# Two graph layers over 32 batches: row vectors by DMA instead of TensorE transposes, a recut turn order, and similarity kernels spread over three engines

**Profile.** One profiled execution on the slowest core, in us unless ns is written; L12 is line 12 of the kernel. 1 busy time (PEld: TensorE's weight loads), 2 busy tenths in 40 slices (PEclk: granted clock), 3 DMA queues, 4 the chain that ended last, 5 costly groups with the idle time before them and its releaser, 6 DMA issues.

```text
span 1126.0 us, 21132 instructions
## 1 busy us (share of the span) xinstructions
PE 1113.2 (99%) x7440; PEld 1009.8 (90%) x7440; DVE 897.1 (80%) x2732; ACT 610.3 (54%) x1182; POOL 79.5 (7%) x107
## 2 busy tenths in 40 slices
PE   8999999999999999999999999999999999999997
PEld 5899999989999989999989999989999989999986
DVE  4777888777888777888777888777888777889765
ACT  4655556555555555555555555555555555555641
POOL 0000000000000000000000000000000000000000
PEclk9999999999999999999999999999999999999999
DMA  5001000111000110000110100111100111100001
GB/s 205 20 20 38 24 25 28 37 37 37 28 24 23 37 37 37 33 23 19 37 37 37 37 19 19 37 37 37 37 19 19 37 37 37 37 19 20 20 20 38
DMA packets 20771, 38.54 MB, mean 34 GB/s; under 512 B 1808, under 2 KB 2320, under 8 KB 20752
## 3 DMA queue, kind: packets, MB, share of 16 engines
q1 hardware_dynamic: 20752, 38.28, 9.7%
HBM read 21.50 MB, written 16.78 MB: 34 GB/s over the span
## 4 chain that ended last, share of the span: by engine, by line
PE 97%; DVE 1%; ACT 1%; DMA 1%; issue 0%; SPq 0%; POOL 0%; DVEq 0%; POOLq 0%
PE bank L290 23%; PE bank L288 23%; PE bank L289 23%; PE bank L331 5%; PE bank L333 5%; PE bank L332 5%; PE bank L295 3%; PE bank L380 2%; PE bank L341 2%; PE bank L351 2%; PE bank L407 1%; DMA xt<-in_x 1%; PE bank L425 0%; SPq L240 0%; DVE pw L824 0%
## 5 line engine op out<-in xcount | busy, mean ns | idle before, releaser
L577 ACT ACTIVATE yt<-bank,rinv_col 128x256 f32<-128x256 f32 x128 | 56.9, 473 | 186.0 <-DVE rinv_col L833 186.0
L331 PE MATMUL bank<-gt_hi,pw_hi 128*128 128x258 f32 x512 | 145.3, 284 | 0.7 <-DVE pw_lo L762 0.5
L333 PE MATMUL bank<-gt_hi,pw_lo 128*128 128x258 f32 x512 | 144.8, 283 | 0.0
L332 PE MATMUL bank<-gt_lo,pw_hi 128*128 128x258 f32 x512 | 144.5, 282 | 0.0
L721 POOL TENSOR_TENSOR rstd<-var_eps,minus_half 128x2 f32<-128x2 f32 x64 | 55.3, 865 | 939.0 <-DVE var_eps L775 939.0
L288 PE MATMUL bank<-m_hi,h2t_hi 128*128 128x512 f32 x256 | 103.9, 406 | 0.0
L839 DVE TENSOR_TENSOR x<-xt,yn 128x512 f32<-128x512 f32 x64 | 41.4, 688 | 78.1 <-ACT yn L583 78.1
L288 PE MATMUL bank<-t_hi,h2t_hi 128*128 128x512 f32 x256 | 102.6, 401 | 0.0
L290 PE MATMUL bank<-m_hi,h2t_lo 128*128 128x512 f32 x256 | 101.6, 397 | 0.0
L289 PE MATMUL bank<-m_lo,h2t_hi 128*128 128x512 f32 x256 | 101.2, 395 | 0.0
L290 PE MATMUL bank<-t_hi,h2t_lo 128*128 128x512 f32 x256 | 100.8, 394 | 0.0
(11 more groups left out here) (158 smaller groups left out, 3130.3 us busy)
## 6 DMA issues: line engine op xcount, KB each, us to landing
xt<-in_x SPq DMA_DIRECT2D x32, 512.0 KB, 3.4
out_x<-result SPq DMA_DIRECT2D x31, 512.0 KB, 2.8
stage_a<-in_wl SPq DMA_DIRECT2D x4, 256.0 KB, 3.5
stage_b<-in_wg SPq DMA_DIRECT2D x1, 1024.0 KB, 8.2
x<-in_wv SPq DMA_DIRECT2D x1, 512.0 KB, 7.7
result<-in_wv SPq DMA_DIRECT2D x1, 512.0 KB, 8.4
out_x<-result SPq DMA_DIRECT2D x2, 256.0 KB, 2.0
wcat<-in_adj_wq_wk SPq DMA_DIRECT2D x1, 258.0 KB, 6.3
```

The source lines that it names most:

```text
L331: nc.tensor.matmul(dst, pw_hi[:, j, ms], gt_hi[:, j, :], start=(j == 0), stop=False)
L332: nc.tensor.matmul(dst, pw_hi[:, j, ms], gt_lo[:, j, :], start=False, stop=False)
L333: last = nc.tensor.matmul(dst, pw_lo[:, j, ms], gt_hi[:, j, :], start=False, stop=(j == FT - 1))
L577: nc.scalar.activation(yt[:, m, :], bank[YT_BANK[m]][:, 0:C], ACT.Copy, scale=rinv_col[:, m:m + 1]).then_inc(s.yt_scaled, 1)
```

**Starting point.**

| | kernel before |
|---|---|
| time, median of 3 runs | 1127.22 us (1125.67 to 1127.39) |
| span of the profiled execution | 1126.0 us (a span; its own time is not told apart from the three above) |
| TensorE matmul busy | 1113.2 us (99%) |
| VectorE busy | 897.1 us (80%) |
| ScalarE busy | 610.3 us (54%) |
| GpSimd busy | 79.5 us (7%) |
| DMA, share of 16 engines | 9.7%, 38.28 MB |
| TensorE's share of the chain that ended last | 97% |

**Reference program.**

```python
h = relu(layernorm(x))                          # first layer
q, k = wq . h, wk . h                           # per batch, rows of 512
scores = leaky_relu(q[None, :] + k[:, None], 0.01)
att = softmax(scores, axis=-1)
x = x + relu(adj @ (h att^T) + bm)

h = relu(layernorm(x))                          # second layer
z_l, z_g, v = h W_lang^T, h W_grav^T, h W_V^T
A_l = relu(z_l z_l^T / (|z_l| |z_l|^T)) * not_eye
A_g = exp(-max(sq + sq^T - 2 z_g z_g^T, 0) / (2 sigma^2)) * not_eye   # sq = |z_g|^2
K_l, K_g = each times adj, each row divided by its sum
out = (w K_l + (1 - w) K_g) v W_O^T
x = x + out
```

**Patch.** The nine `row_of` transposes of a turn leave TensorE. The SP queue writes k and the largest q (a tile of 128 x 5) to a DRAM scratch tensor and reads it back broadcast to all partitions (`write_k`, `read_k`), and likewise the norms (128 x 4). VectorE then shifts and clamps the row over 512 columns and ScalarE takes its exponential; ScalarE sorts the norm rows with one copy. `adj_h` is done a turn ahead, between the Gram matrices and the mixing, in two halves; both halves of the values stand at the end of the turn, the transposed K and the mixing in its middle; h2t has two buffers. Four x buffers take the place of two x and two x1, and the residual is written in place. In the similarity kernels, GpSimd multiplies the mask by the inverse norm row, one VectorE operation does max, mask and row sum, ScalarE adds the squared norm as the bias of the exponential and scales K_g by its row coefficient, and the clamp of the distance at 0 becomes a minimum with 1 behind the exponential. The diff, cut to its core:

```diff
-        xt = [sb(f"xt{p}", [P, RT, N]) for p in range(2)]
-        x1 = [sb(f"x1_{p}", [P, RT, N]) for p in range(2)]
+        xt = [sb(f"xt{k}", [P, RT, N]) for k in range(4)]
...
+            def write_k(c):
+                sp.wait_ge(s.q_top_done, c.n + 1)
+                sp.dma_start(k_scratch[:, :], qk[:, FT:2 * FT + 1]).then_inc(s.k_out, 16)
+
+            def read_k(c):
+                sp.wait_ge(s.k_out, 16 * (c.n + 1))
+                sp.dma_start(k_rows[:, :, :].rearrange("q p s -> q (p s)"),
+                             k_scratch.rearrange("p s -> (p s)").partition_broadcast(P)).then_inc(s.k_in, 16)
+
+            def write_norms(e):
+                sp.wait_ge(s.norms_done, (RT + 1) * (e.n + 1))
+                sp.dma_start(norm_scratch[:, :], norms[:, :, :].rearrange("p s r -> p (s r)")).then_inc(s.norm_out, 16)
+
+            def read_norms(e):
+                sp.wait_ge(s.norm_out, 16 * (e.n + 1))
+                sp.dma_start(norm_rows, norm_scratch.rearrange("p s -> (p s)").partition_broadcast(P)).then_inc(s.norm_in, 16)
...
+            def turn(b, norm0, load, finish):
+                a, e = after(b, 2), after(b, -1)
+                if norm0:
+                    write_k(a)
+                write_norms(b)
+                if norm0:
+                    read_k(a)
+                read_norms(b)
+                if finish:
+                    store(e)
+                    if load:
+                        load_x(after(e, 4))
...
-            def row_of(dst, col):
...
-            def max_q(c):
...
-
-            def rows_r(c):
...
-            def rows_norms(b):
...
-            def turn(b, _, finish):
-                c, e = after(b, 1), after(b, -1)
-                if not finish:
-                    pe.wait_ge(s.m_lo_done, 2)
-                adj_h(c, finish)
+            def turn(b, norm0, finish):
+                a, c, e = after(b, 2), after(b, 1), after(b, -1)
                 pe.wait_ge(s.h2t_hi_done, 2 * (b.n + 1))
                 pe.wait_ge(s.h2t_lo_done, 2 * (b.n + 1))
-                if not finish:
-                    pe.wait_ge(s.m_lo_done, FT)
-                pe.wait_ge(s.gt_lo_done, FT * c.n + 2)
-                values(b, 0)
-                max_q(c)
-                project(ul_hi, ul_lo, s.tl_done, TL_BANK, (0, 1))
-                project(ul_hi, ul_lo, s.tl_done, TL_BANK, (2, 3))
-                rows_r(c)
-
-                pe.wait_ge(s.v_lo_done, RT * b.n + 1)
-                project(ug_hi, ug_lo, s.tg_done, TG_BANK, (0, 1))
-                if finish:
-                    transpose_k(e)
-                project(ug_hi, ug_lo, s.tg_done, TG_BANK, (2, 3))
-                if finish:
-                    pe.wait_ge(s.kt_lo_done, b.n)
+                project(b, ul_hi, ul_lo, s.tl_done, TL_BANK, (0, 1))
+                project(b, ul_hi, ul_lo, s.tl_done, TL_BANK, (2, 3))
+                pe.wait_ge(s.gt_lo_done, FT * (c.n + 1))
+                if finish:
                     pe.wait_ge(s.v_lo_done, RT * b.n)
-
-                    mix(e, 0, OUT_BANK)
-                    mix(e, 1, OUT_BANK)
+                project(b, ug_hi, ug_lo, s.tg_done, TG_BANK, (0, 1))
+                project(b, ug_hi, ug_lo, s.tg_done, TG_BANK, (2, 3))
                 pe.wait_ge(s.tl_lo_done, 2 * (b.n + 1))
                 weighted(c, (0, 1))
                 weighted(c, (2,))
                 weighted(c, (3,))
+                pe.wait_ge(s.tg_lo_done, 2 * (b.n + 1))
+                if not finish:
+                    pe.wait_ge(s.m_lo_done, FT)
+                half_gram(b, 0)
+                transpose_y(c)
+                half_gram(b, 1)
+                if norm0:
+                    adj_h(a, (0, 1))
+                if finish:
+                    pe.wait_ge(s.relu_done, RT * (c.n + 1))
+                    transpose_k(e)
+                turn_over(b)
+                if norm0:
+                    adj_h(a, (2, 3))
+                if finish:
+                    pe.wait_ge(s.kt_lo_done, b.n)
+                    mix(e, 0)
+                    mix(e, 1)
+                if norm0:
+                    pe.wait_ge(s.gt_lo_done, FT * a.n + 2)
+                transpose_h2(c)
+                if norm0:
+                    pe.wait_ge(s.gt_lo_done, FT * (a.n + 1))
+                values(b, 0)
                 if finish:
                     pe.wait_ge(s.added, RT * b.n)
-                pe.wait_ge(s.tg_lo_done, 2 * (b.n + 1))
-                half_gram(0, 0, FT // 2)
-                transpose_y(c)
-                half_gram(0, FT // 2, FT)
-                half_gram(1)
-                values(b, 1, 0, 1)
-                turn_over(b)
-                values(b, 1, 1, FT)
-                transpose_h2(c)
-                rows_norms(b)
+                values(b, 1)
...
+            def exp_row(c):
+                act.wait_ge(s.t_row_done, c.n + 1)
+                nc.scalar.activation(r_row[:, :], r_row[:, :], ACT.Exp, bias=neg_shift[:, 0:1],
+                                     scale=1 - SLOPE).then_inc(s.r_row_done, 1)
...
+            def sort_norms(b):
+                act.wait_ge(s.norm_in, 16 * (b.n + 1))
+                nc.scalar.copy(norm_row.rearrange("q s (r p) -> q (s r) p", p=P),
+                               norm_rows.rearrange("q (p k) -> q k p", p=P)).then_inc(s.norms_sorted, 1)
 
             def distance_kernel(b):
-                act.wait_ge(s.dist2_done, RT * (b.n + 1))
-                nc.scalar.activation(ag[:, :, :], dist[:, :, :], ACT.Exp,
-                                     scale=gate_inv[:, 1:2]).then_inc(s.ag_done, 1)
+                act.wait_ge(s.dist_done, b.n + 1)
+                act.wait_ge(s.sq_bias_done, b.n + 1)
+                for r in range(RT):
+                    nc.scalar.activation(ag[:, r, :], dist[:, r, :], ACT.Exp, bias=sq_bias[:, r:r + 1],
+                                         scale=gate_inv[:, 1:2]).then_inc(s.ag_done, 1)
+
+            def scale_kg(b):
+                act.wait_ge(s.row_coef_done, b.n + 1)
+                for r in range(RT):
+                    nc.scalar.activation(dist[:, r, :], kg[:, r, :], ACT.Copy,
+                                         scale=row_coef[:, 1, r:r + 1]).then_inc(s.kg_scaled_done, 1)
...
+            def masks(e):
+                pool.wait_ge(s.norms_sorted, e.n + 1)
+                nc.gpsimd.tensor_tensor(adj_n, adj_off[:, :, :], norm_row[:, 0:1, :].broadcast_to((P, RT, C)),
+                                        ALU.mult).then_inc(s.adj_n_done, 1)
...
             def max_of_q(c):
-                dve.wait_ge(s.q_row_done, c.n + 1)
-                nc.vector.reduce_max(q_max[:, :], bank[ROW_BANK][:, 0:P], AX_X).then_inc(s.q_max_done, 1)
-
-            def columns(c):
+                dve.wait_ge(s.k_in, 16 * (c.n + 1))
+                nc.vector.reduce_max(q_max[:, :], k_rows[:, :, FT], AX_X).then_inc(s.q_max_done, 1)
+
+            def clamp_row(c):
                 dve.wait_ge(s.q_max_done, c.n + 1)
-                nc.vector.tensor_scalar(cols[:, 1, :], qk[:, :, 1], q_max[:, 0:1], T_MAX, ALU.add,
-                                        ALU.min).then_inc(s.cols_done, 1)
-                nc.vector.tensor_scalar(cols[:, 0, :], qk[:, :, 0], q_max[:, 0:1], None,
-                                        ALU.subtract).then_inc(s.cols_done, 1)
+                nc.vector.tensor_scalar(r_row[:, :].rearrange("q (j p) -> q p j", p=P), k_rows[:, :, 0:FT],
+                                        q_max[:, 0:1], T_MAX, ALU.add, ALU.min).then_inc(s.t_row_done, 1)
...
             def kernels(b):
-                dve.wait_ge(s.norm_copied, b.n + 1)
-                dve.wait_ge(s.sq_done, 4 * (b.n + 1))
-                gl, gg = gram[:, :, 0:C], gram[:, :, C:2 * C]
+                dve.wait_ge(s.norms_sorted, b.n + 1)
                 nc.vector.scalar_tensor_tensor(
-                    out=dist[:, :, :], in0=gg, scalar=-2.0, in1=norm_row[:, 1:2, :].broadcast_to((P, RT, C)),
+                    out=dist[:, :, :], in0=gram[:, :, C:2 * C], scalar=-2.0,
+                    in1=norm_row[:, 1:2, :].broadcast_to((P, RT, C)),
                     op0=ALU.mult, op1=ALU.add).then_inc(s.dist_done, 1)
-                nc.vector.scalar_tensor_tensor(
-                    out=al[:, :, :], in0=gl, scalar=0.0, in1=norm_row[:, 0:1, :].broadcast_to((P, RT, C)),
-                    op0=ALU.max, op1=ALU.mult).then_inc(s.al_done, 1)
-                dve.wait_ge(s.dist_done, b.n + 1)
-                for r in range(RT):
-                    nc.vector.tensor_scalar(dist[:, r, :], dist[:, r, :], sq[:, 1, r:r + 1], 0.0, ALU.add,
-                                            ALU.max).then_inc(s.dist2_done, 1)
-
-            def masked(b, src, ready, count, dst, g, done):
...
+
+            def masked_l(b):
+                dve.wait_ge(s.adj_n_done, b.n + 1)
+                for r in range(RT):
+                    nc.vector.scalar_tensor_tensor(
```

(229 more changed lines are left out.)

267 lines of the change are left out of this document (131 added, 136 removed).

**Predicted.** TensorE was taken to bound the kernel, with 97% of the chain. 1127.2 - 31.7 (transposes) + 3 (small stalls) + 5 (head and tail) = 1103.5 us; predicted 1103 us, range 1093 to 1122 us.

**Outcome.** Slower: a run takes 2.4% more time than it did.

The changed kernel took 1152.96 us (median, 1149.69 to 1158.85), the kernel before 1127.22 us: a ratio of 1.0238, 95% interval 1.0209 to 1.0268. It is slower by 2.4%, where 1103 us had been forecast. The profiled execution is the slowest of the four (1158.85 us, with a span of 1157.1 us), so what its trace shows of lost time is rather too much than too little.

A forecast was written before the change was run, and what follows sets the result against it.

The forecast's parts named there:

- Nine row transposes of 0.11 us leave each turn, 31.7 us over the run, all of it on the path.: TensorE's turns: transposes for r, squared norms, inverse norms and largest q go, saving 0.99 us a turn, if TensorE stays the bound.
- Nothing is added on TensorE.: TensorE in every turn: the change only takes transposes away, so the 0.99 us a turn has no added work against it.
- The mask product and the DMA traffic run beside the rest.: GpSimd and DMA in each turn: their work overlaps the other engines; the sum gave it no separate time.
- VectorE's load falls by about 2 us a turn.: VectorE in each turn: busy 28 us before, about 2 us less after, so it has room.
- The round trip of k takes 4 to 5 us and hides, with about a microsecond to spare.: Steady turns: two DMA transfers in series, 4 to 5 us, covered by values (5.6 us) and projections (7 us).
- 3 us for small stalls in all.: Whole run: an allowance of 3 us added to the forecast for small stalls.
- Head and tail together 5 us.: Run's ends: first weights and last batch's kernels each wait some 2 to 3 us more, with nothing to hide it.
- The strongest way to the other side: Every turn: round trip or new relu-to-h2-transpose chain outlasts its cover by 1.5 us, 48 us back; slower by over 0.2%: chance 0.12.

The follow-up runs named there:

- best variant: Changed kernel with its loop written out on every engine and GpSimd's mask product waiting until the weights' low parts are done: 1123.76 us, 0.9966 of before.

**Why the prediction was wrong.**

The direction was missed. Two losses of like size, which the sum did not have, made the kernel slower; taking both away gave back 29.2 us (1152.96 to 1123.76 us), more than the 25.7 us by which it was slower than the kernel before. The first has nothing to do with rows or masks: the four x buffers made the loop body four turns long instead of two, and after each jump back the engines stand still for want of instructions. The kernel before, with nothing changed but a body of four turns, took 1154.64 us against 1127.24 us (+27.4 us). The changed kernel with its loop written out took 1140.68 us instead of 1152.96, so 12.3 us there. The second is that GpSimd's mask product runs beside VectorE's low parts of the weights (pw_lo) and holds one of the four up: 12.5 us with the loop kept (1140.46 us with the product moved behind them) and 16.9 us with it written out (1123.76 us). What is still missing from the forecast with both away, 1123.76 against 1103.5 us, lies almost wholly in the head and the tail, 23.5 us by the trace where 5 us had been allowed; no run isolates them. With both taken away the change is a small gain, 0.9966 of the kernel before.

Point by point:

- *Nine row transposes of 0.11 us leave each turn, 31.7 us over the run, all of it on the path.* The size is right: with both losses away a turn is 32.81 us, against 33.71 - 0.99 = 32.72. In the changed kernel as it stood, an ordinary turn was 33.09 us, so about a third of the gain was gone even there.
- *"Nothing is added on TensorE."* This is the step that failed, by what it left out. Nothing is added to its matmuls, but its program now jumps back over four turns. The instruction queue moved 75 packets instead of 12, and the six turns over a jump were 20.8 us longer than their neighbours. VectorE, whose program jumps as well, was idle 2.7 to 4.6 us after each jump. The longer body comes with the four buffers, and the prediction gave it no term. The Trainium skill, "Runtime: NRT & Kernel Launch", section "Instruction fetch mechanics", says that a taken branch whose target is outside the window held by the engine forces a fetch of the target before execution goes on. The traces agree: no turn of the kernel before is longer than 33.71 us over its jumps of two turns, and it fetches nothing on that queue in its loop; with a body of four TensorE stands still for 2.8 to 3.3 us after each jump, and a packet of instructions starts as the stop begins. In that kernel the stop also costs a second time: behind five of the six the granted clock was at the lower of its two levels, 1.2 GHz, for 3.4 us, 1.5 us lost each time. In the changed kernel the clock fell so in two of the six turns over a jump, the two longest (38.2 and 37.4 us). The same section gives TensorE four times the instruction memory of most others. With the loop written out on TensorE alone, the kernel still had 28.1 us of such waits on VectorE (1161.09 us).
- *"The mask product and the DMA traffic run beside the rest."* Failed for the mask. Four pw_lo, which read two SBUF tensors each, took 3.59 us beside the 1.37 us product, and 2.49 us without it; the whole 1.1 us falls on the one that began just after the product. The Trainium skill, "GPSIMD Engine Reference", section "1. Specifications", has in its table that GpSimd shares its SBUF interfaces with VectorE and contends with VectorE instructions that have two SBUF inputs. The traces agree: pw_lo went from 684 to 939 ns on the mean, and with the product moved, VectorE's statistics, with one input, took 0.68 us beside it as elsewhere. But two inputs alone did not slow VectorE: the distance operation, which also has two and began 0.16 us before the moved product, kept its 0.69 us, and the product took 1.68 us instead of 1.37.
- *VectorE's load falls by about 2 us a turn.* It fell by 0.3 us with the collision (897.1 to 887.0 us over 32 turns) and by 1.3 without it (856.0 us); VectorE was not the limit, so this cost nothing by itself.
- *The round trip of k takes 4 to 5 us and hides, with about a microsecond to spare.* Mis-sized. The two landings took 1.4 to 4.0 us and 3.3 to 5.9 us, medians 1.6 and 3.9, so 5.5 us by the medians and 7.25 us in one of the turns where they were on the path, and the collision took 1.1 us of the time that had to cover them. With the mask moved and the loop written out, only two of 30 turns were over 33.2 us, so late trips cost almost nothing there.
- *3 us for small stalls in all.* Mis-sized. The 24 turns that cross no jump held 7.7 us more than 33.09 us each, on top of the 0.28 us a turn by which the collision lengthened every one (33.09 against 32.81).
- *Head and tail together 5 us.* Mis-sized by 16 us, as large a miss as either loss above. They were 21.1 us (8.1 and 13.0) in the changed kernel, and 23.5 in the best variant, by the trace alone; no run isolates them. About 3 of the 8.1 us in the head are TensorE's clock: in two places on the path it waited 1.8 us for VectorE and was granted 1.2 GHz for 3.4 us soon after, which the head of the kernel before had not at all (an estimate: 16 matmuls each time at 0.21 us a step instead of 0.12). In the tail the last batch's norms go by DMA, are sorted and multiply the mask before VectorE can make K_l. The timeline there (start us, length us, engine, line, operation):

```profile
1132.26 0.69 POOL L742 TENSOR_TENSOR norms<-sq_guard,minus_half 128x2 f32<-128x2 f32 x1 [15.46 <-DVE sq_guard L909]
...
1134.38 0.32 SPq L247 DMA_DIRECT2D stage_b<-norm_scratch  x1
...
1139.46 1.11 ACT L664 COPY stage_b<-stage_b 128x512 f32<-128x512 f32 x1
...
1140.64 1.77 POOL L746 TENSOR_TENSOR stage_b<-adj_off,stage_b 128x512 f32<-128x512 f32 x1 [7.42 <-ACT stage_b L664]
1142.45 0.42 DVE L922 SCALAR_TENSOR_TENSOR kl<-stage_a,stage_b 128x256 f32<-128x256 f32 x1 [1.16 <-POOL stage_b L746]
```

From the end of the norms (1132.95 us) to the first use of the mask are 9.5 us, and TensorE's wait ahead of the last transposes of K is 7.8 us; in the kernel before it was 1.8 us. The whole gain left in the best variant's 30 turns, 26.0 us, is nearly eaten by these 23.5.

The strongest way to the other side had been named as a latency chain that outlasts its cover by 1.5 us in every turn, at about 1148 us. The time came near that figure, but not by that way: most turns were 33.1 us, and the loss sat in six of them, in the overlap of two engines, and at the two ends.

**What to carry to other kernels.**

When a change needs more buffers in rotation, look at what this does to the loop body: its length in instructions is a cost of its own, and a body longer than what an engine holds pays at each jump, by three to five microseconds here. Writing the loop out on one engine is not enough while another still jumps. A stop of TensorE may also cost a second time, in matmuls at the lower clock behind it; the granted clock of the stretch behind a stop shows it. Before moving an elementwise product to GpSimd, look at what VectorE does in that stretch; beside operations with two SBUF inputs it is not free, and the one that begins second was the one held up here, so put the product where VectorE's critical operation does not follow on it. One wait that moved it by a few microseconds gave back 12.5 to 16.9 us. A gain per turn has to be set against the ends of the pipeline, where a latency that every steady turn hides is paid in full.

**What the runs showed of the hardware that was not expected.**

- Jumping back over four turns stops TensorE for 2.8 to 3.3 us (in the kernel before with a body of four) and VectorE for about 4.7 us (with TensorE's loop alone written out); jumping back over two turns costs neither anything that the trace shows.
- Writing out the loop on TensorE alone is worse than leaving it (1161.09 us against 1152.96), though the loop written out everywhere is better (1140.68). Why is open.
- Behind five of six such stops TensorE's granted clock was at half for 3.4 us: 24 matmuls took 4.4 to 4.5 us instead of 2.97.
- Beside a 1.37 us product on GpSimd one VectorE operation with two SBUF inputs, which began 0.13 us after it, took 1.78 us instead of 0.68; with the product moved, a like operation began first and kept its 0.69 us, and the product took 1.68 us. So the two took turns, and the later one paid.
- A write of 2.5 KB from 128 partitions, 20 bytes each, landed after 1.4 us at best and 4.0 us at worst, in the same place of the program.
